# Two graph layers on eight cores: the last head's weights folded into the node gates, support sums moved ahead, one GpSimd addition less

## The chip, the cores and the metric

The kernel runs on the 8 cores of one Trainium2 chip, each with 512 of 4096 nodes as its own. There is no exchange between the cores. The metric is the device time of the slowest core in microseconds (us), as the median of several executions.

## What is computed

```
h = relu(layernorm(x));  x1 = x + gat0(h, adj)         # layer 0, one head
h = relu(layernorm(x1)); out = x1 + layer1(h, adj)     # layer 1, three heads

gat0:   hw = h @ W.T; score[i,j] = leaky(a_dst[i] + a_src[j]) on adj
        elu(softmax-like(score) @ hw)
layer1: A = adj without its diagonal
        edge = gru(A @ h, h, edge weights)
        per head o: hp = A @ (h @ W[o]); e = leaky([hp, 0] @ a[o])
                    agg[o] = softmax(e over A) @ h @ W[o]
        node = gru(mean over the 3 heads of agg[o], h, node weights)
        result = diag(adj) * (edge + node)
gru(x, h): r = sigmoid(x Wr + h Ur + b); z = sigmoid(x Wz + h Uz + b)
           n = tanh(x Wn + b + r * (h Un + b)); (1 - z) * n + z * h
```

The last line of the gru is computed as n + z * (h - n).

## The kernel before

**The head (until about 30 us).** For eight groups q of 512 nodes TensorE centers x (L1095), ScalarE applies relu (`copy(q)`, L487), TensorE multiplies with the weights (`products(q)`, L1104), and VectorE and ScalarE scale two tiles each out of PSUM (`keep(q)`, L740 and L494). Row variances go through three square roots on ScalarE (`root(b)`, L481), the last one over groups 5 to 7. Then a global maximum, `unread` matmuls (L1111) whose result nobody reads, exponentials, and a broadcast of factors (L1138). The SyncE queue loads the inputs and, behind them, `rows8(0)`, x in fp32 for a residual much later. The GpSimd queue loads the mask in groups of four tiles of 128 rows (`load_mask`, L407).

**Layer 0 (30 to 264 us).** Four column blocks c by 32 tiles j. ScalarE makes `rel` (L594), VectorE makes `w` (L886), TensorE multiplies eight 128-column pieces of it with `hx` (L1194). The work behind block c - 1 (drain, residual, layernorm, turned features, scores) lies between the tiles of block c.

**The seam (264 to 302 us).** The last block's chain has nothing to hide behind: drains, `score_parts(2)` (L859 to L866), residuals, layernorm on VectorE, norms on ScalarE (L556) and VectorE (L927, L931), then TensorE turns the last eight tiles (`turn_features(6)` and `(7)`, L1155), ScalarE and VectorE each copy one result out, and `scores(6)` and `scores(7)` (L1171) follow. `score_sums(c)` (L1214) is 64 matmuls over the mask; before the turn TensorE does those of c = 0, 1, 2 in one go, and after the scores that of c = 3. `support(n)` (L1227) does n of the 32 tiles of A @ h, two matmuls each; its 32 tiles are dealt out by hand as filler over this stretch and the first units of the next. Then the scores' maxima and exponentials go to and fro between TensorE and VectorE (L1253, L1258, L1261), and a further pass over the mask (L1267).

**The attention units (302 to 369 us).** 24 units n, eight per head. VectorE makes a unit's operands (L976, L986, L1000), ScalarE shifts four tiles of it (`weights(n)`, L646), TensorE does 32 matmuls (`attend(n)`, L1312). Between units: the edge gates after unit 8, node gate products with h after unit 16 (L1340, L1341, L1343), the turn of head 1's result after unit 21 (L1325, copied by ScalarE at L661), and the product of heads 0 and 1 with their weights after unit 22 (L1351). GpSimd finishes the edge cell with three operations (L470, L472, L474).

**The tail (from 369 us).** Head 2's result is divided (L1038), turned (L1356), copied (L682), multiplied with its weights (L1361), copied with a factor 1/3 (L685), and multiplied with the input matrices of the node gates (L1365, L1367, L1371). The sum of the edge and the node cell is formed on TensorE by transposing matmuls into PSUM (L1375, L1380, L1384). VectorE adds x1 and the result is stored.

Each engine works its instructions in the written order, so a waiting instruction holds back all behind it. Nothing but the semaphores orders the engines.

Of the kernel before, what the change touches and what calls it, by code (L numbers as in the profile page):

```python
# [40 lines left out]
def graph_layers(nc, x, x_t, adj_b, w0_pack, gat_w, gat_w_t, gat_a,  # L41
# [27 lines left out]
    with main:  # L69
# [34 lines left out]
        adj_in = [sem(f"adj_in{g}") for g in range(G1)]  # L104

# [65 lines left out]
        n_t, cell_n, y = temp[:, 4, :], temp[:, 5, :], temp[:, 7, :].rearrange("p (k f) -> p k f", f=F)  # L171
# [3 lines left out]
        we = [xg[:, 3 * k:3 * (k + 1), :] for k in range(2)]  # L175
        wn = [oe[:, 3 * k:3 * (k + 1), :] for k in range(2)]
# [59 lines left out]
        x1_over, h1_dve, last_copied = sem("c_x1_over_mean"), sem("c_h1_dve"), sem("d_last_copied")  # L236
# [63 lines left out]
        def at_es(b):  # L300
            return bank[2 + b][:, 0:2 * P]

        def at_in(b):
            return bank[(7, 1)[b]][:, 0:2 * P]

        def at_turn(b):
            return bank[(7, 0)[b]][:, 0:2 * P]

        def at_y(k):
            return bank[2 + k // 2][:, 2 * P + k % 2 * P:3 * P + k % 2 * P]  # L310
# [9 lines left out]
        def _(sp):  # L320
# [10 lines left out]
            rows8(0)  # L331
# [9 lines left out]
            sp.wait_ge(w_done, T // 2)  # L341
            factors(1)
# [52 lines left out]
            sp.dma_start(gw, gat_w.rearrange("h f g -> f h g")).then_inc(gw_in, 16)  # L395
# [6 lines left out]
        def _(pool):  # L402
            def load_mask(n):
# [13 lines left out]
            for n in range(G1):  # L417
# [54 lines left out]
            pool.tensor_tensor(cell_e, cell_e, zg, ALU.mult).then_inc(mixed, 1)  # L472
            pool.wait_ge(mixed, 2)
            pool.tensor_tensor(cell_e, cell_e, new, ALU.add).then_inc(cell_ready, 1)  # L474

        @block.scalar
        def _(act):
# [34 lines left out]
            root(2)  # L512
            copy(6)
            keep(4)
            copy(7)
# [152 lines left out]
            for n in range(NU):  # L668
# [9 lines left out]
                if n % GU == 6 and n > GU:  # L678
                    keep_agg(n // GU - 1)
# [3 lines left out]
            for b in range(2):  # L683
                act.wait_ge(es_done, b + 1)
# [751 lines left out]
```

## Time and profile before

| what | value |
|---|---|
| median of 3 executions | 385.06 us (384.78 to 386.25) |
| the profiled execution | 382.08 us, of which its slowest core's span is 380.3 us |
| spans of the eight cores in it | 376.3 to 380.3 us |
| busy share of the slowest core | TensorE 96%, VectorE 80%, ScalarE 73%, GpSimd 20% |
| mean granted TensorE clock of the cores | 0.986 to 1.000 |
| SBUF loads of the mask | 32 by GpSimd's queue, the DMA engines 94% busy from 45 to 290 us |

The span runs from a core's first to its last instruction. The time of an execution holds about 1.8 us around it. A TensorE matmul in fp32 is two records in the trace. A granted clock of 1.00 is 2.4 GHz and 0.50 is 1.2 GHz; a stretch between has some of both.

### The profile page before, as it was taken

Reading aid. Unit: us, or ns where it says so; the run is one execution under the profiler, and the core shown is the slowest. Engines: PE = TensorE matmul, PEld = TensorE weight load, DVE = VectorE, ACT = ScalarE, POOL = GpSimd, SP = SyncE. Lnnn points to the kernel's source line nnn. Section 1 sums busy time; section 2 is a strip of 40 time slices with the busy share of each in tenths; the row PEclk is TensorE's granted clock in tenths of the full one; section 3 lists DMA queues with packets and bytes.
Section 4 is the critical chain, followed back from the end, with each engine's and each line's share of the span. In section 5 each row is a group of like instructions: output and inputs, shape, how many; then the busy total and the mean of one; then the engine's idle time right before and its main releaser. Section 6 shows DMA issues by size and latency. Waiting matters only on the chain.

```text
span 380.3 us, 8646 instructions; the slowest of 8 cores (376.3 to 380.3 us)
## 1 busy us (share of the span) xinstructions
PE 366.7 (96%) x3611; PEld 331.3 (87%) x3611; DVE 302.7 (80%) x532; ACT 277.6 (73%) x365; POOL 74.5 (20%) x97
## 2 busy tenths in 40 slices
PE   7989999999999999999999999999899999999987
PEld 4779999999999999999999999998364678597975
DVE  2868777778998878899887899976832988999944
ACT  2568766765888968878987887993330697999963
POOL 1231010013010100401002000004100495445510
PEclk9999999999999999999999999999958999999999
DMA  7999999999999999999999999130968214323200
GB/s 204 283 116 85 84 85 112 85 85 85 108 82 110 83 130 116 85 88 94 109 123 120 89 86 81 16 112 19 399 153 235 44 32 63 57 43 58 43 2 28
DMA packets 29174, 38.35 MB, mean 101 GB/s; under 512 B 4144, under 2 KB 16848, under 8 KB 29136
## 3 DMA queue, kind: packets, MB, share of 16 engines
q0 software_dynamic: 16032, 23.88, 63.6%
q1 hardware_dynamic: 12960, 13.79, 13.8%
q8 instruction: 28, 0.46, 0.5%
q10 hardware_dynamic: 144, 0.13, 0.1%
q14 instruction: 10, 0.08, 0.1%
HBM read 78.39 MB, written 2.38 MB: 212 GB/s over the span
## 4 chain that ended last, share of the span: by engine, by line
PE 73%; DVE 11%; ACT 8%; DMA 3%; issue 3%; SPq 1%; POOL 0%; DVEq 0%; ACTq 0%
PE banks L1194 56%; PE banks L1312 5%; ACT mask L646 4%; DMA xs<-in_x 2%; DVE w L886 2%; DVE mask L1000 1%; PE banks L1214 1%; PE banks L1227 1%; PE banks L1155 1%; DMA mask<-full 1%; ACT rel L594 1%; PE banks L1171 1%; DVE stats L726 1%; DVE mask L986 1%; SPq L326 1%
## 5 line engine op out<-in xcount | busy, mean ns | idle before, releaser
L1194 PE MATMUL banks<-hx,w 128*128 128x129 f32 x2048 | 231.2, 275 | 0.6 <-DVE w L875 0.4
L1194 PEld LDWEIGHTS banks<-hx,w 128*128 128x128 f32 x2048 | 229.6, 192 | 1.4 <-DVE w L886 0.8
L886 DVE SCALAR_TENSOR_TENSOR w<-rel,scal,mask 128x1024 f32<-128x1024 f32 x127 | 162.6, 1293 | 31.9 <-PE banks L1194 26.3
L594 ACT ACTIVATE rel<-rrow,scal 128x1024 f32<-128x1024 f32 x96 | 117.1, 1235 | 25.0 <-DVE w L886 24.5
L646 ACT ACTIVATE mask<-mask,late 128x512 int16<-128x512 bf16 x94 | 58.6, 710 | 5.0 <-DVE mask L1000 4.5
L407 POOL DMA_DIRECT2D mask<-in_adj_b x32 | 23.1, 727 | 158.4 <-DMA mask<-in_adj_b 144.0
L1312 PEld LDWEIGHTS banks<-mask 128*128 128x128 bf16 x768 | 44.6, 98 | 8.9 <-issue 4.4
L1312 PE MATMUL banks<-mask 128*128 128x129 f16 x768 | 49.3, 221 | 1.9 <-ACT mask L646 1.8
L594 ACT ACTIVATE rel<-banks,scal 128x1024 f32<-128x1024 f32 x31 | 37.2, 1204 | 14.7 <-DVE w L886 14.7
L1000 DVE TENSOR_TENSOR mask<-m,est 128x2048 bf16<-128x2048 bf16 x23 | 29.0, 1261 | 0.0
L451 POOL COPY full<-late 128x4 f32<-128x4 f32 x24 | 20.2, 848 | 30.0 <-DVE late L966 28.7
L425 POOL TENSOR_TENSOR mask<-mask,off 128x1024 fp8e4<-128x1024 fp8e4 x4 | 9.1, 2280 | 68.6 <-DVE w L886 68.5
L986 DVE TENSOR_TENSOR mask<-full,mask 128x516 f16<-128x516 f32 x24 | 18.4, 767 | 2.6 <-DMA mask<-full 2.6
L1227 PE MATMUL banks<-mask,h 128*128 128x512 fp8e4 x64 | 17.9, 411 | 0.0
L457 POOL DMA_DIRECT2D mask<-full x22 | 11.7, 530 | 27.7 <-DVE full L976 27.2
L976 DVE TENSOR_TENSOR full<-mask,late 128x512 f32<-128x512 f32 x24 | 16.3, 682 | 0.0
L1214 PE MATMUL banks<-mask,cols 128*32 128x512 fp8e4 x256 | 15.7, 408 | 0.0
L1214 PEld LDWEIGHTS banks<-mask,cols 128*32 128x32 bf16 x256 | 7.0, 103 | 8.6 <-issue 1.9
L1104 PEld LDWEIGHTS banks<-w_all,h0t 128*128 128x128 f32 x64 | 9.2, 207 | 4.8 <-issue 2.9
L726 DVE BATCH_NORM_STATS2 stats<-xs 128x6 f32<-128x128 f32 x32 | 6.9, 279 | 6.3 <-DMA xs<-in_x 6.3
L1227 PEld LDWEIGHTS banks<-mask,h 128*128 128x128 f16 x64 | 6.2, 107 | 5.5 <-issue 1.5
L1095 PE MATMUL banks<-h,cmat 128*128 128x512 f32 x16 | 10.2, 725 | 0.6 <-DMA h<-in_x_t 0.6
(238 smaller groups left out, 270.4 us busy)
## 6 DMA issues: line engine op xcount, KB each, us to landing
mask<-in_adj_b POOLq DMA_DIRECT2D x32, 512.0 KB, 54.3
m<-mask POOLq DMA_DIRECT2D x4, 1024.0 KB, 7.4
mask<-full POOLq DMA_DIRECT2D x22, 129.0 KB, 2.3
h<-in_x_t SPq DMA_DIRECT2D x8, 256.0 KB, 7.4
xs<-in_x SPq DMA_DIRECT2D x8, 256.0 KB, 7.9
xg<-in_x SPq DMA_DIRECT2D x4, 512.0 KB, 14.3
mask<-h_d SPq DMA_DIRECT2D x4, 512.0 KB, 7.1
rrow<-r_d SPq DMA_DIRECT2D x3, 512.0 KB, 11.9
```

Source lines behind the costliest of these rows:

```text
L407: pool.dma_start(mask[:, c, g * JG1:(g + 1) * JG1, :].rearrange("p (h t) i -> p h (t i)", h=2), adj_b[c, g].rearrange("h p i -> p h i")).t ...
L451: pool.tensor_copy(full[:, n % FB, :, F], g_all[:, o, unit_rows(n)]).then_inc(column_ready, 1)
L594: act.activation(rel[:, k % 2, :], rrow[:, c % 2, :] if c else wide, ACT.Relu, bias=nes[:, j:j + 1], scale=es2[:, j:j + 1]).then_inc(rel_d ...
L646: act.activation(uw[:, row, :].bitcast(I16), uw[:, row, :], ACT.Relu, bias=kb[:, o, row:row + 1]).then_inc(va_done, 1)
L886: v.scalar_tensor_tensor(w[:, k % SLW, :], rel[:, k % 2, :], es[:, j:j + 1], mask[:, c, j, :], ALU.add, ALU.mult).then_inc(w_done, 1)
L976: v.tensor_tensor(full[:, n % FB, :, 0:F], h1f[:, unit_rows(n), :], g_all[:, o, unit_rows(n)].unsqueeze(2).to_broadcast([P, Q, F]), ALU.mu ...
L986: v.tensor_tensor(xh[:, 1, o, unit_rows(n), :], full[:, n % FB, :, :], xh[:, 0, o, unit_rows(n), :], ALU.subtract).then_inc(low_ready, 1)
L1000: v.tensor_tensor(uw[:, unit_rows(n), :], m16[:, unit_rows(n), :], nrow[:, o, :].unsqueeze(1).to_broadcast([P, Q, CW]), ALU.mult).then_inc ...
L1194: last = pe.matmul(acc[c % 2][it // PER][:, at:at + F1], w[:, k % SLW, it * P:(it + 1) * P], hx[:, j, 0:F1], start=j == 0 and it % PER == ...
L1214: last = pe.matmul(banks[32 * g:32 * (g + 1), b, :], cols[:, j, :], mask[:, k, j, i:i + CW], start=j == 0, stop=j == T - 1, tile_position= ...
L1227: last = pe.matmul(bank[2], h2[:, j, part, :], own[:, j, :], start=j == 0 and part == 0, stop=j == T - 1 and part == 1)
L1312: last = pe.matmul(acc2(o)[:, it // 2, it % 2, :], uw[:, j, it * P:(it + 1) * P], xh[:, part, o, j, :], start=j == 0 and it % 2 == 0 and p ...
```

## The change

It has these parts.

1. Head: `rows8(0)` is issued after tile 16 of layer 0 instead of ahead of it; the first mask group is loaded as two halves with a semaphore each; `root(2)` stands behind `copy(6)` and `keep(4)`; `unread(5)` becomes `unread(3)`.
2. Seam: `score_parts(2)` leaves VectorE's chain and stands behind the norms; both copies of the turned features are ScalarE's, ahead of a table load; the last scores have a PSUM bank of their own; `score_sums(2)` is moved behind the scores; nine support tiles are put ahead of the turn. In all 27 of 32 tiles are done before unit 0, where it was 15.
3. Units: head 2's weights are multiplied with the node gates' matrices into `folded` after unit 16, and copied by ScalarE after its unit 17. The turn of head 1 moves to behind unit 19, the product of heads 0 and 1 (two 512-wide fp32 matmuls) to behind unit 21, and its gate products (six, 256 wide) behind unit 22.
4. Tail: head 2's turned result goes straight into the gates through `folded`. The edge cell's last addition is left out on GpSimd; TensorE adds `new` by four more transposing matmuls.

```diff
@@ sync
-            rows8(0)
...
             sp.wait_ge(w_done, T // 2)
+            rows8(0)
...
-            for k in range(C1 - 1):
+            for k in range(C1 - 2):
                 sp.wait_ge(part_summed, k + 1)
                 h1_back(k)
...
+            sp.wait_ge(part_summed, C1 - 1)
+            h1_back(C1 - 2)
...
-            sp.dma_start(gw, gat_w.rearrange("h f g -> f h g")).then_inc(gw_in, 16)
+            sp.dma_start(gw[:, 0:H - 1, :], gat_w[0:H - 1].rearrange("h f g -> f h g")).then_inc(gw_in, 16)
+            sp.dma_start(gw[:, H - 1, :], gat_w_t[H - 1]).then_inc(gw_in, 16)
@@ gpsimd
+            def load_first():
+
+                for h, landed in ((0, first_in), (1, adj_in[0])):
+                    pool.dma_start(mask[:, 0, 2 * h:2 * h + 2, :].rearrange("p t i -> p (t i)"), adj_b[0, 0, h])\
+                        .then_inc(landed, 16)
...
-            pool.tensor_tensor(cell_e, cell_e, zg, ALU.mult).then_inc(mixed, 1)
-            pool.wait_ge(mixed, 2)
-            pool.tensor_tensor(cell_e, cell_e, new, ALU.add).then_inc(cell_ready, 1)
+            pool.tensor_tensor(cell_e, cell_e, zg, ALU.mult).then_inc(cell_ready, 1)
@@ scalar
-            root(2)
             copy(6)
             keep(4)
+            root(2)
             copy(7)
...
-            act.activation(warm[:, 1:2], b76[:, 0:1], ACT.Exp)
             keep_turned(NG - 2)
+            keep_turned(NG - 1)
             for half in range(2):
                 high(C1 - 1, half)
+            act.activation(warm[:, 1:2], b76[:, 0:1], ACT.Exp)
...
-                if n % GU == 6 and n > GU:
-                    keep_agg(n // GU - 1)
+                if n == GU + 6:
+                    keep_agg(0)
+                if n == 2 * GU + 1:
+                    act.wait_ge(es_done, 1)
+                    act.activation(folded.rearrange("p g f -> p (g f)"), bank[7][:, 0:3 * F], ACT.Copy, scale=1.0 / H)\
+                        .then_inc(n_ready, 1)
+                if n == 2 * GU + 4:
+                    keep_agg(1)
+                if n == 2 * GU + 6:
+                    act.wait_ge(es_done, 2)
+                    act.activation(n_two, bank[2], ACT.Copy, scale=1.0 / H).then_inc(n_ready, 1)
...
-            for b in range(2):
-                act.wait_ge(es_done, b + 1)
-                act.activation(n_t[:, side(b)], at_es(b), ACT.Copy, scale=1.0 / H).then_inc(n_ready, 1)
@@ vector
             for b in range(BANKS):
                 drain(C1 - 1, b)
-            score_parts(C1 - 2)
...
-            v.wait_ge(ht_turned, NG)
-            v.tensor_copy(turned_to(NG - 1), turn_bank(NG - 1)).then_inc(last_copied, 1)
+            score_parts(C1 - 2)
             low(C1 - 1, 0)
             score_parts(C1 - 1)
@@ tensor
-            unread(5, bank[7], ident)
+            unread(3, bank[7], ident)
...
-            for c in range(C1 - 1):
+            for c in range(C1 - 2):
                 score_sums(c).then_inc(part_summed, 1)
+            support(9)
             turn_features(NG - 2)
             turn_features(NG - 1)
             support(2)
             scores(NG - 2)
             scores(NG - 1)
-            support(2)
+            score_sums(C1 - 2).then_inc(part_summed, 1)
             score_sums(C1 - 1).then_inc(sums_done, 1)
...
-            support(1)
+            support(2)
             pe.wait_ge(dg_ready, 1)
...
-            support(1)
+            support(3)
...
-            support(1)
+            support(2)
...
-            support(4)
+            support(5)
...
                 attend(n)
-                if n < 6:
-                    support((15, 18, 21, 24, 27, 30, T)[n + 1] - (15, 18, 21, 24, 27, 30, T)[n])
+                if n < 2:
+                    support((27, 30, T)[n + 1] - (27, 30, T)[n])
...
+                    pe.wait_ge(gw_in, 32)
+                    pe.wait_ge(aggt_ready, 1)
+                    pe.matmul(bank[7][:, 0:3 * F], gw[:, H - 1, :], wn[0].rearrange("p g f -> p (g f)"),
+                              start=True, stop=True).then_inc(es_done, 1)
...
+                if n == 2 * GU + 3:
+                    pe.wait_ge(n_ready, 1)
+                    turn_agg(1)
+                if n == 2 * GU + 5:
                     pe.wait_ge(aggt_ready, H - 1)
                     for k in range(H - 1):
...
+                        last = pe.matmul(bank[2], gw[:, k, :], agg_t[k], start=k == 0, stop=k == H - 2)
+                    last.then_inc(es_done, 1)
+                if n == 2 * GU + 6:
+                    pe.wait_ge(n_ready, 2)
+                    for b in range(2):
+                        pe.matmul(at_r(b), wn[0][:, 0, :], n_two[:, side(b)], start=False, stop=False, skip_group_check=True)
+                        pe.matmul(at_in(b), wn[0][:, 2, :], n_two[:, side(b)], start=True, stop=False, skip_group_check=True)
+                        pe.matmul(at_z(b), wn[0][:, 1, :], n_two[:, side(b)], start=False, stop=False, skip_group_check=True)
...
-                pe.matmul(at_es(b), gw[:, H - 1, :], agg_t[H - 1][:, side(b)], start=False, stop=True,
-                          skip_group_check=True).then_inc(es_done, 1)
-            for b in range(2):
-                pe.wait_ge(n_ready, b + 1)
-                pe.matmul(at_r(b), wn[0][:, 0, :], n_t[:, side(b)], start=False, stop=True,
+                pe.matmul(at_r(b), folded[:, 0, :], agg_t[H - 1][:, side(b)], start=False, stop=True,
                           skip_group_check=True).then_inc(r_done, 1)
...
-            for k in range(Q):
-                pe.matmul(at_y(k), cell_e[:, k * P:(k + 1) * P], ident[:, :],
-                          start=k % 2 == 0, stop=False, skip_group_check=True)
+            for part in (new, cell_e):
+                for k in range(Q):
+                    pe.matmul(at_y(k), part[:, k * P:(k + 1) * P], ident[:, :],
+                              start=part is new and k % 2 == 0, stop=False, skip_group_check=True)
```

## Rows read from the trace of the kernel before

**Rows 1.** The cores' spans and mean granted clocks.

```profile
core 0: 378.9 us, clock 0.995
core 5: 380.3 us, clock 0.986
core 6: 376.3 us, clock 1.000
```

**Rows 2.** Timeline of core 5's head: start, us, engine, line, [idle before <-releaser].

```profile
20.50 0.21 ACT L481 ACTIVATE mv<-mv 128x12 f32<-128x12 f32 x1 [1.40 <-DVE mv L713]
...
21.25 2.17 PE L1104 MATMUL banks<-w_all,h0t 128*128 128x131 f32 x16 [0.49 <-ACT h0t L487]
...
25.41 1.38 PE L1111 MATMUL banks<-ident 128*128 128x128 f32 x10
...
28.86 0.75 DVE L875 SCALAR_TENSOR_TENSOR w<-rel,scal,mask 128x512 f32<-128x512 f32 x1 [1.25 <-DMA mask<-in_adj_b]
```

**Rows 3.** Timeline of core 5's seam, VectorE.

```profile
266.16 0.17 DVE L859 COPY scal<-banks 128x24 f32<-128x24 f32 x1
...
267.93 0.55 DVE L812 SCALAR_TENSOR_TENSOR oe<-oe 128x384 f32<-128x384 f32 x1
```

**Rows 4.** Timeline of the seam, core 5, TensorE.

```profile
276.55 1.30 PE L1155 MATMUL banks<-ident,rel 128*128 128x128 f32 x8 [2.25 <-ACT rel L556]
...
289.51 1.04 PE L1227 MATMUL banks<-mask,h 128*128 128x512 fp8e4 x4
```

**Rows 5.** Timeline of the seam, core 6, TensorE.

```profile
264.40 10.54 PE L1214 MATMUL banks<-mask,cols 128*32 128x512 fp8e4 x192
277.21 1.09 PE L1155 MATMUL banks<-ident,rel 128*128 128x128 f32 x8 [2.27 <-ACT rel L556]
278.14 1.03 PE L1227 MATMUL banks<-mask,h 128*128 128x512 fp8e4 x4
279.21 1.05 PE L1171 MATMUL banks<-wa,oe 128*128 128x3 f32 x8
...
285.77 1.04 PE L1227 MATMUL banks<-mask,h 128*128 128x512 fp8e4 x4
...
291.20 0.60 PE L1227 MATMUL banks<-mask,h 128*128 128x512 fp8e4 x2
292.08 1.97 PE L1267 MATMUL banks<-mask,cols 128*32 128x128 fp8e4 x128 [0.28 <-ACT cols L631]
```

**Rows 6.** Timeline of the seam, core 0, TensorE.

```profile
280.69 1.03 PE L1171 MATMUL banks<-wa,rel 128*128 128x3 f32 x8
...
282.76 5.27 PE L1214 MATMUL banks<-mask,cols 128*32 128x512 fp8e4 x64 [0.16 <-DVE cols L866]
```

**Rows 7.** Timeline of the units, core 6, ScalarE.

```profile
312.76 7.46 ACT L646 ACTIVATE mask<-mask,late 128x512 int16<-128x512 bf16 x12 [2.05 <-DVE mask L1000]
...
340.56 19.70 ACT L646 ACTIVATE mask<-mask,late 128x512 int16<-128x512 bf16 x32
360.17 0.58 ACT L661 ACTIVATE h<-banks 128x512 f32<-128x512 f32 x1
```

**Rows 8.** Timeline of the units, core 6, TensorE.

```profile
341.42 4.83 PE L1312 MATMUL banks<-mask 128*128 128x129 f16 x64 [0.55 <-ACT mask L646]
...
347.86 1.02 PE L1343 MATMUL banks<-h_t,oe 128*128 128x512 f32 x2
348.72 9.78 PE L1312 MATMUL banks<-mask 128*128 128x129 f16 x160
...
362.69 1.99 PE L1312 MATMUL banks<-mask 128*128 128x129 f16 x32
```

**Rows 9.** Timeline of core 5's tail, TensorE.

```profile
370.51 1.13 PE L1361 MATMUL banks<-h,cols 128*128 128x256 f32 x4
371.69 0.70 PE L1365 MATMUL banks<-h,oe 128*128 128x256 f32 x2
...
374.38 1.05 PE L1375 MATMUL banks<-ident,h 128*128 128x128 f32 x8
...
376.87 0.61 PE L1384 MATMUL banks<-ident,h 128*128 128x128 f32 x4
```

More of the change, by code:

```diff
@@ L416, in _ @@
             pool.wait_ge(x_in[NG - 2], 16)
-            for n in range(G1):
+            load_first()
+            for n in range(1, G1):
                 load_mask(n)
@@ L692, in _ @@
                 act.wait_ge(i_read, b + 2)
-                act.activation(new[:, side(b)], new[:, side(b)], ACT.Tanh, bias=bi[:, 1, 2:3]).then_inc(t_ready, 1)
+                act.activation(new_n[:, side(b)], new_n[:, side(b)], ACT.Tanh, bias=bi[:, 1, 2:3]).then_inc(t_ready, 1)
                 act.wait_ge(z_done, b + 2)
@@ L1070, in _ @@
                 v.wait_ge(r_ready, b + 2)
-                v.scalar_tensor_tensor(new[:, side(b)], bank[G_H][:, side(b)], bh[:, 1, 2:3], rg[:, side(b)],
+                v.scalar_tensor_tensor(new_n[:, side(b)], bank[G_H][:, side(b)], bh[:, 1, 2:3], rg[:, side(b)],
                                        ALU.add, ALU.mult).then_inc(hn_read, 1)
@@ L1074, in _ @@
                 v.wait_ge(hn_read, b + 2)
[L1075 removed]
+                v.tensor_tensor(new_n[:, side(b)], new_n[:, side(b)], at_in(b), ALU.add).then_inc(i_read, 1)
             for b in range(2):
                 v.wait_ge(t_ready, b + 2)
[L1078 removed]
+                step(v.tensor_tensor(cell_n[:, side(b)], h_t[:, side(b)], new_n[:, side(b)], ALU.subtract))
                 v.wait_ge(z_ready, b + 2)
@@ L1170, in scores @@
                     if q >= NG - 2:
-                        last = pe.matmul(p_s[:, at:at + H], turned_to(q)[:, k * P:(k + 1) * P], wa[:, :],
+                        last = pe.matmul(bank[5][:, at:at + H], turned_to(q)[:, k * P:(k + 1) * P], wa[:, :],
                                          start=True, stop=True)
@@ L1360, in _ @@
                 pe.wait_ge(aggt_ready, H + b)
-                pe.matmul(at_es(b), gw[:, H - 1, :], agg_t[H - 1][:, side(b)], start=False, stop=True,
-                          skip_group_check=True).then_inc(es_done, 1)
-            for b in range(2):
-                pe.wait_ge(n_ready, b + 1)
-                pe.matmul(at_r(b), wn[0][:, 0, :], n_t[:, side(b)], start=False, stop=True,
+                pe.matmul(at_r(b), folded[:, 0, :], agg_t[H - 1][:, side(b)], start=False, stop=True,
                           skip_group_check=True).then_inc(r_done, 1)
-                pe.matmul(at_in(b), wn[0][:, 2, :], n_t[:, side(b)], start=True, stop=True,
+                pe.matmul(at_in(b), folded[:, 2, :], agg_t[H - 1][:, side(b)], start=False, stop=True,
                           skip_group_check=True).then_inc(in_done, 1)
@@ L1379, in _ @@
                 for k in range(2 * b, 2 * b + 2):
-                    pe.matmul(at_y(k), new[:, k * P:(k + 1) * P], ident[:, :],
+                    pe.matmul(at_y(k), new_n[:, k * P:(k + 1) * P], ident[:, :],
                               start=False, stop=False, skip_group_check=True)
```

39 lines of the change are left out of this document (18 added, 21 removed).

## The prediction, made before the changed kernel ran

> **What bounds the kernel now.** I read the cores first [rows 1], since the time is that of the slowest. The reader is to see that cores doing the same work differ by 4 us, and that the longest span has the low clock. Then the chain of work that ended last, by line: the 2048 matmul records of layer 0 are 56% of it, with TensorE busy without a gap. The change touches nothing inside that stage. Behind it I went through the timelines, stage by stage, on core 5 (the slowest) and on core 6 (the undisturbed one), looking for which engine waits.
>
> In the head ScalarE is the late one: it stands 1.40 us in front of the third square root, `copy(6)` is queued behind it, and TensorE's last 16 products wait for that [rows 2].
>
> In the seam VectorE's chain decides when TensorE can turn the last features. TensorE has stood 2.25 us by then [rows 4, 5]. On core 6 the clock stays full, and from the turn's start to the first support tile behind the last `score_sums` it is 285.77 - 277.21 = 8.56 us [rows 5]. On core 5 the same work takes 289.51 - 276.55 = 12.96 us [rows 4], with a granted clock of 0.50 for most of it. So 4.4 us of core 5's span are the clock's. Core 0 keeps the clock over its gap but falls to 0.50 at about 282.7, behind the scores: its 64 sums take 5.27 us [rows 6] where core 6 needs 10.54 / 3 = 3.51 [rows 5]. It loses 1.6 to 1.8 us.
>
> In the units ScalarE is the pacemaker from about unit 5, after VectorE's chain has let it wait 2.05 us [rows 7]: 32 tiles in 19.6 us, 0.613 each, 2.45 us a unit. TensorE needs 9.61 / 5 = 1.92 us a unit when nothing holds it (five units, 160 matmuls in 9.78 us with the latency of the last [rows 8]). It waits for ScalarE until unit 16 ends, 0.55 us behind it. Then come the node gates' products, and from 346.1 to its last unit's end at 364.55 TensorE of core 6 has practically no gap: 2.6 of gates, seven units of 1.92, a turn of 0.44 and a product of 1.7 make 18.2 of 18.5 us. This is what I want the reader to see: behind unit 16 TensorE and ScalarE are both full.
>
> **The head.** `copy(6)` need no longer wait. Its input is centered by 19.0, so it runs from 19.1; the products that started at 21.25 [rows 2] start when the centering of group 7 ends, at 20.65. That is 0.6 us. `unread(3)` takes away four of ten records of 0.13, 0.5 us, of which the exponentials' own latency leaves 0.35. The rest of the chain to the first `w` follows. The mask was just in time: VectorE waited 1.25 us for it [rows 2]. A start 0.95 us earlier needs it earlier, and half a group instead of a whole one (groups land some 6 us apart, so 3 us) covers that. ScalarE's second half tile was the later release anyway, so this wait is worth nothing more. `rows8(0)`, moved past the head in SyncE's queue, is needed at block 1's sixth tile, 40 us after its new place. Sum: -0.95, between -0.3 (only the unread matmuls) and -1.2.
>
> **The seam at full clock.** `score_parts(2)` leaves the chain: 267.93 - 266.16 = 1.77 us earlier for the residuals [rows 3], so core 6 could turn at 275.44. TensorE by then: two `score_sums`, 7.03 from 264.40, to 271.4 [rows 5]; nine support tiles of 0.43 (four matmuls in 1.03 with their latency, 0.215 spacing), to 275.3. The gap is 0.15 us instead of 2.27. Then the turn 0.93, two support tiles 0.86, the scores 0.9 each [rows 5], `score_sums(2)` and `(3)` 7.03: 286.1, against 285.77 before. ScalarE's two copies in a row (0.6 each) end at 277.2, ahead of the second scores at 278.15, and the moved `score_parts(2)` and the copies' table load end before their users need them. So the seam loses 0.3 us at full clock: the gap was filled with more work (seven support tiles net, 3.0 us, and the 0.16 us wait) than it had room for. The support work put in is not on the path later, since in units 1 to 6 ScalarE and VectorE pace, so it gives nothing back there. Behind the seam `support(3)` ends at 291.20 + 1.29 = 292.5, and the mask pass that began at 292.08 [rows 5] begins 0.4 us late; the other added tiles fall in waits. Together +0.7, between +0.3 and +1.2.
>
> **The clock.** With the 2.25 us gap gone core 5 should keep 2.4 GHz. The slowest core is then core 0, 378.9 less its 1.6: 377.3, and 3.0 us of the maximum are gone. The low end is 0 (it falls anyway), the high end 4.4.
>
> The Trainium skill, "TensorE: Matmul & The Clock Gate", section "What's actually happening", has a block that sets the clock "based on how busy the PE has been recently". By the filled gap it gives the 3.0 us; by the scores, three-column matmuls that leave the array nearly empty, it would still fall, and core 0's row shows such a fall with only a 0.16 us wait near it. This is the slower rival below.
>
> **The units.** TensorE gets the folded product, 384 of 512 columns of 0.86 us (the start of L1343 to the next row [rows 8]), 0.65, and six gate products of 256 columns, 0.43 each, 2.6. The product of heads 0 and 1 costs the same 1.7 in either shape, and the turn only moves. ScalarE gets two copies at 0.5 (as L661, 0.47 to the next tile [rows 7]), and one wait: its tiles of unit 17 end at 347.9, while the folded product behind unit 16 and the h products ends at 349.4. It stands until 349.6. Behind its copy, tiles of units 18 and 19 come to 355.0, the turned copy and unit 20, 21 and 22 to 362.8. TensorE follows it at 0.55 us through units 18 to 21 (360.9), does the product (362.6), unit 22 (364.5), the six gate products (367.1) and unit 23 (369.05). Before, unit 23 ended at 362.69 + 1.86 = 364.55 [rows 8]. That is +4.5: 3.2 of work and 1.3 of gaps. ScalarE alone would end only 2.7 later, and unit 23's operands from VectorE are in time by 4 us. GpSimd's left-out addition (2.1 us) gives VectorE back some of what it lost beside it in units 22 and 23, which nothing waits for now. Low end +1.0 (ScalarE's two copies only), high end +5.
>
> **The tail.** The product with head 2's weights and the copy go: 371.69 - 370.51 = 1.18 us [rows 9]. The four added transposes of `new` are eight records like those of L1375, 0.11 each, 0.9. They stood against some slack: TensorE waited 0.16 and 0.1 before its last eight pairs. Counted out from the z gate's start at 372.34: 0.86, 1.78, 1.8, which is 376.8, and the last pair, begun at 376.87, ended at 377.33 [rows 9]. So -0.55; ends -0.3 and -1.2.
>
> **The sum.** -0.95 + 0.7 + 4.5 - 0.55 = +3.7 on a core whose clock doesn't fall in either kernel. The slowest core: 377.3 + 3.7 = 381.0 against 380.3, +0.7, so 382.8 for the profiled execution's 382.08. That execution is 3.0 us under the median of the runs shown. The profile of one execution can't say what the others lost. I add the difference: 385.06 + 0.8 = 385.9 us.
>
> **The rivals.** *The clock falls all the same*, in the scores, at the mostly idle stretch after them, or elsewhere. For it: core 0. Against it: core 6, which has the same scores and never falls. A late core with core 0's loss gives 387.5, with core 5's 390. It decides once any core that ends late loses over 1.1 us. 30%.
>
> *TensorE's additions in the units are hidden*, the other side: if TensorE is not full behind unit 16, because units run closer to ScalarE or the busy time is modelled too long, only ScalarE's copies (1.0 us) remain of the 4.5, and the result is -2.8, 382.3 us. For it: the profile's ends of matmuls are modelled. Against it: the starts are not, and 160 matmuls in 9.6 us follow one another. It decides when over 2.6 us of the 4.5 are covered. 18%.
>
> *The other executions lost more to the clock than the profiled one*, so a held clock is worth 4.4 or more instead of 3.0: 384 or less. For it: the median stands 3 us over the profiled time. 10%. The forecast itself, 384 to 387.5, has 42%.
>
> **The numbers.** A run of this kernel tells 0.5%, 1.9 us, from no change. Below 383.1: the second rival, and half of the third: 24%. Above 387.0: most of the first, and the forecast's upper edge: 32%. The range takes in 382 for a covered unit stage, and 389.3 for a clock that falls on a late core; 390 and over is left out.
>
> **What would show it.** Right: in the slowest core no stretch at 0.50 between 274 and 288; the turn about 2 us earlier after the sums' start with hardly a wait; the stretch from the folded product to unit 23's end 4 to 5 us longer, with a ScalarE wait of 1.6 us in front of the 384-wide copy; head 2's turned copy to the r gate in 0.4 us; VectorE's first `w` at 27.9. Wrong: a TensorE gap in units 20 to 23 as large as the added work, a VectorE wait for the first mask half, or a low clock after the scores. The prediction fails most easily on the clock, whose loss is of the size of all else together.

## The result and the profile after

| | before | after |
|---|---|---|
| median of 14 executions | 384.92 us | 388.18 us |
| ratio, 95% interval | | 1.0086 [1.0065, 1.0106] |
| profiled execution | 382.08 us | 386.47 us |
| its slowest core | core 5, 380.3 us | core 6, 384.7 us |
| ratio in the control, both kernels in one later job | | 1.0058 [1.0038, 1.0078] |

The change makes the kernel slower, by 0.6 to 0.9%, 2.2 to 3.3 us. The ratios leave out single executions in which four cores ran at a low clock throughout (411.83 us among the 14 after). The forecast was +0.8 us, with 387.0 us as the point from which it would count as slower. The time is inside the forecast's range and on the wrong side of that point. Its likeliest class was "no change".

**The cores** of the changed kernel, to be read against [rows 1]:

```profile
core 3: 382.3 us, clock 0.991
core 5: 383.2 us, clock 0.996
core 6: 384.7 us, clock 0.996
```

Core 5 has most of its clock back (0.986 before), and is 2.9 us longer all the same. Core 6 lost none before and hardly any after, so its 8.4 us are cost that the clock of the seam has no part in. That is more than twice the sum of +3.7.

**The stages.** I cut each core's span at five starts: of layer 0's first product, of the last block's score sums, of unit 0, of the node gates' products with h, and of head 2's first turn. Means over the eight cores in us, of the first profiles and of the controls' (both kernels profiled again in the same job):

| stretch | before | after | control before | control after |
|---|---|---|---|---|
| to the first product | 29.9 | 29.0 | 30.3 | 28.4 |
| layer 0, to the score sums | 234.3 | 236.5 | 234.3 | 235.2 |
| sums to unit 0, least and most | 33.4 to 37.9 | 34.2, all cores | 33.4 to 37.9 | 34.2, all cores |
| unit 0 to the h products | 48.3 to 48.7 | 48.3 to 48.6, three cores 50.1 to 50.3 | 48.3 to 49.0 | 48.4 to 48.6, three cores 50.1 to 50.3 |
| h products to the last turn | 19.6 | 24.0 | 19.6 | 24.0 |
| last turn to the end | 10.7 | 10.1 | 10.7 | 10.1 |

Four of the six rows are what the sum said (the first only in the first pair; in the controls the first product comes 1.9 us earlier, twice the sum's 0.95). Two it did not have: a unit stage 1.8 us longer on three cores, and a longer layer 0. In the first pair layer 0 took back more than the head gave: it ended 1.3 us later than before, in the controls 1.0 us earlier.

The seam's clock on core 5 between 278 and 287 us, before and then after (the number behind PE's, PEld's, DVE's, ACT's and POOL's busy times is the granted clock):

```profile
278.00:287.00 9.00, 9.00 (x52) 5.28 (x54) 2.63 (x7) 1.54 (x4) 0.00 (x0) 0.50 0.72 175
278.00:287.00 9.00, 9.00 (x145) 4.93 (x144) 2.59 (x7) 2.59 (x5) 0.00 (x0) 1.00 0.87 213
```

**The head** of core 6 after, against [rows 2]:

```profile
20.98 0.21 ACT L488 ACTIVATE mv<-mv 128x12 f32<-128x12 f32 x1 [0.46 <-DVE mv L726]
20.89 2.01 PE L1119 MATMUL banks<-w_all,h0t 128*128 128x131 f32 x16
...
28.23 0.75 DVE L892 SCALAR_TENSOR_TENSOR w<-rel,scal,mask 128x512 f32<-128x512 f32 x1 [0.83 <-ACT rel L592]
```

The releaser of the first `w` is what to read: it was the mask, now it is ScalarE's `rel`, on all eight cores. The half group arrives in time. [rows 2] are another core's, so the times are compared as means over the cores: the last 16 product records start 0.6 us earlier (0.9 in the controls), where 0.6 was worked out, and the first `w` 0.9 us earlier (1.9 in the controls).

**The seam** of core 6, TensorE, against [rows 5]:

```profile
266.19 7.09 PE L1227 MATMUL banks<-mask,cols 128*32 128x512 fp8e4 x128
273.22 4.06 PE L1240 MATMUL banks<-mask,h 128*128 128x512 fp8e4 x18
277.23 1.09 PE L1170 MATMUL banks<-ident,rel 128*128 128x128 f32 x8
...
280.80 7.09 PE L1227 MATMUL banks<-mask,cols 128*32 128x512 fp8e4 x128
287.82 1.04 PE L1240 MATMUL banks<-mask,h 128*128 128x512 fp8e4 x4
```

The turn has no bracket any more: nothing waits in front of it. It comes 277.23 - 266.19 = 11.04 us after the first sum, where [rows 5] have 12.81. Up to the first support tile behind the last sums it is 21.63 us against 285.77 - 264.40 = 21.37.

**The units and the tail** of core 6, TensorE, against [rows 8] and [rows 9]:

```profile
345.88 4.83 PE L1326 MATMUL banks<-mask 128*128 128x129 f16 x64 [0.55 <-ACT mask L654]
...
352.33 1.02 PE L1357 MATMUL banks<-h_t,oe 128*128 128x512 f32 x2
353.19 0.81 PE L1360 MATMUL banks<-oe,cols 128*128 128x384 f32 x2
353.83 6.28 PE L1326 MATMUL banks<-mask 128*128 128x129 f16 x96
...
365.33 1.94 PE L1370 MATMUL banks<-h,cols 128*128 128x512 f32 x4
367.10 1.98 PE L1326 MATMUL banks<-mask 128*128 128x129 f16 x32
368.92 0.65 PE L1375 MATMUL banks<-h,oe 128*128 128x256 f32 x2
...
371.56 1.99 PE L1326 MATMUL banks<-mask 128*128 128x129 f16 x32
374.55 0.77 PE L1382 MATMUL banks<-ident,h 128*128 128x128 f32 x4 [1.00 <-DVE h L1053]
375.46 0.70 PE L1387 MATMUL banks<-h,xg 128*128 128x256 f32 x2
```

Starts give the added work: the folded product 353.83 - 353.19 = 0.64 us, the six gate products 371.56 - 368.92 = 2.64. The stretch is 24.0 us instead of 19.6. ScalarE in the same place, against [rows 7]:

```profile
345.02 7.46 ACT L654 ACTIVATE mask<-mask,late 128x512 int16<-128x512 bf16 x12
354.04 0.49 ACT L690 ACTIVATE xg<-banks 128x384 f32<-128x384 f32 x1 [1.55 <-PE banks L1360]
354.42 7.45 ACT L654 ACTIVATE mask<-mask,late 128x512 int16<-128x512 bf16 x12
```

It stands 1.55 us for the folded product, which TensorE reaches only behind two units (4.83 us) and 2.6 us of gate products with h, and which itself takes 0.64. And in the first units, on three cores, it stands longer than the 2.05 us of [rows 7]:

```profile
317.23 7.46 ACT L654 ACTIVATE mask<-mask,late 128x512 int16<-128x512 bf16 x12 [3.92 <-DVE mask L1015]
```

### The profile page after: what moved, and what is told of

The parts are those of the page before. It is cut to its first block, busy times and chain, and to the rows that moved or that the text cites. A ratio compares the mean times of both kernels' runs of the same rounds, so it can differ in the third digit from the quotient of the medians.

```text
span 384.7 us, 8668 instructions; the slowest of 8 cores (381.3 to 384.7 us)
## 1 busy us (share of the span) xinstructions
PE 368.0 (96%) x3621; PEld 332.5 (86%) x3621; DVE 301.8 (78%) x531; ACT 278.6 (72%) x366; POOL 72.1 (19%) x97
## 3 DMA queue, kind: packets, MB, share of 16 engines
HBM read 78.39 MB, written 2.38 MB: 210 GB/s over the span
## 4 chain that ended last, share of the span: by engine, by line
PE 68%; ACT 9%; DVE 8%; DMA 8%; issue 3%; SPq 2%; another core or an unknown queue 1%; POOL 0%; DVEq 0%
PE banks L1207 51%; ACT mask L654 7%; DMA mask<-in_adj_b 5%; DVE w L903 4%; PE banks L1227 4%; PE banks L1326 3%; DMA xs<-in_x 2%; PE banks L1240 2%; DVE mask L1015 1%; PE banks L1170 1%; DMA mask<-full 1%; SPq L325 1%; SPq L326 1%; DVE mask L1001 1%
## 5 line engine op out<-in xcount | busy, mean ns | idle before, releaser
L903 DVE SCALAR_TENSOR_TENSOR w<-rel,scal,mask 128x1024 f32<-128x1024 f32 x127 | 164.7, 1313 | 34.0 <-PE banks L1207 15.1
L1326 PEld LDWEIGHTS banks<-mask 128*128 128x128 bf16 x768 | 45.9, 100 | 14.3 <-issue 8.9
L1326 PE MATMUL banks<-mask 128*128 128x129 f16 x768 | 52.1, 225 | 6.2 <-ACT mask L654 5.9
L415 POOL DMA_DIRECT2D mask<-in_adj_b x31 | 22.1, 721 | 148.0 <-DMA mask<-in_adj_b 148.0
L1001 DVE TENSOR_TENSOR mask<-full,mask 128x516 f16<-128x516 f32 x24 | 17.5, 731 | 4.3 <-DMA mask<-full 4.3
L1240 PE MATMUL banks<-mask,h 128*128 128x512 fp8e4 x64 | 15.5, 380 | 0.0
L1227 PE MATMUL banks<-mask,cols 128*32 128x512 fp8e4 x256 | 14.2, 379 | 0.0
```

Source lines behind the costliest of these rows:

```text
L415: pool.dma_start(mask[:, c, g * JG1:(g + 1) * JG1, :].rearrange("p (h t) i -> p h (t i)", h=2), adj_b[c, g].rearrange("h p i -> p h i")).t ...
L903: v.scalar_tensor_tensor(w[:, k % SLW, :], rel[:, k % 2, :], es[:, j:j + 1], mask[:, c, j, :], ALU.add, ALU.mult).then_inc(w_done, 1)
L1001: v.tensor_tensor(xh[:, 1, o, unit_rows(n), :], full[:, n % FB, :, :], xh[:, 0, o, unit_rows(n), :], ALU.subtract).then_inc(low_ready, 1)
L1227: last = pe.matmul(banks[32 * g:32 * (g + 1), b, :], cols[:, j, :], mask[:, k, j, i:i + CW], start=j == 0, stop=j == T - 1, tile_position= ...
L1240: last = pe.matmul(bank[2], h2[:, j, part, :], own[:, j, :], start=j == 0 and part == 0, stop=j == T - 1 and part == 1)
L1326: last = pe.matmul(acc2(o)[:, it // 2, it % 2, :], uw[:, j, it * P:(it + 1) * P], xh[:, part, o, j, :], start=j == 0 and it % 2 == 0 and p ...
```

## The experiments

Each ratio is against the kernel before, run in the same job on one chip. There were three such jobs, in which the kernel before had medians of 383.3, 383.2 and 383.4 us. The controls come first, since the other ratios are to be read against them and not against 1.0086; they ran in the second job.

**Both kernels again, unchanged.**

> The kernel before once more, unaltered, profiled in the same job. Sums to unit 0 33.4 us on a core with a full clock and up to 37.9 on one without, on at least half of the cores over 34.5; layer 0 234.0 to 234.9. If the mask's pace swallows the earlier start of the changed kernel, the end of layer 0 lies at most 0.5 us from that of the changed one, though the start lies 1.2 us later.

> The changed kernel once more, unaltered, so that its stages are read on the same chip in the same hour as the next three. If the 2.4 us that layer 0 was longer in its first profile are the mask's lateness through rows8(0), they come back; if they were that execution's fortune, layer 0 is 234.5 to 235.9 us as in the run with the load at the head. Sums to unit 0 34.2, products with h to the last turn 24.0, tail 10.1 on every core whose clock stays full.

Measured: before 1.0002 [0.9982, 1.0021], after 1.0058 [1.0038, 1.0078], 385.15 us. The loss stands, a third smaller. In the profiles the slowest cores are 382.0 and 382.7 us: +0.7, which is the forecast's figure, and still the ratio of all runs says +2.2. One profile of each kernel isn't enough to judge the maximum over eight cores. The cores of before, in this job:

```profile
core 0: 381.9 us, clock 0.986
core 3: 382.0 us, clock 0.987
core 5: 380.8 us, clock 0.986
core 6: 376.7 us, clock 0.995
```

Three cores have a mean clock of 0.986 or 0.987 here, as three had in the first profile (cores 1, 2 and 5; [rows 1] show the last). In both profiles these three took 37.8 to 37.9 us from the sums to unit 0. Core 6 lost 0.8 us over the seam here and none in [rows 1].

**The residual's rows back at the head.** The first after profile had layer 0 longer by 2.2 us, and `rows8(0)` is one DMA of the change that runs beside it.

```diff
+            rows8(0)
...
             sp.wait_ge(w_done, T // 2)
-            rows8(0)
```

> The changed kernel with one thing undone: rows8(0), the 512 KB load of x, is issued at the end of the head again. Theory A (the load in the middle of layer 0 is what makes the mask late): the mask group that lands at 77.4 to 80.1 us in the changed kernel lands at 76 to 78 again, layer 0 (first product to first score sum) takes 234 to 235 us instead of 235.0 to 237.9, and the time falls by 1.5 to 2.5 us against the changed kernel, to a ratio of about 1.003 to the kernel before. Theory B (the mask transfers' own pace holds layer 0, and the earlier start only runs into it): the load merely moves its cost to the front, layer 0 stays at 236 to 237 us, and the ratio stays at 1.007 to 1.010. Theory C (the longer layer 0 was the fortune of one profiled execution): as B in the ratio, but with layer 0's length scattered without regard to the load.

Measured: 1.0050 [1.0027, 1.0072]. Layer 0 has 235.1 us, the control with the load in its new place 235.2. This theory falls: the moved load costs nothing that can be seen, and of the 2.2 us more than half were that execution's own. Two of the cores (0 and 1) show where the clock can still fall with the new seam: it is at 0.50 for 3.4 us from 289.3 and 290.0, in the mostly idle stretch behind the twelve-column matmuls, not in the scores. They take 35.8 us from the sums to unit 0, 1.6 more than the others.

**The head and the seam without the rest** (parts 1 and 2 of the change).

```diff
             copy(6)
             keep(4)
+            root(2)
...
             for c in range(C1 - 2):
                 score_sums(c).then_inc(part_summed, 1)
+            support(9)
```

> The kernel before with the head and the seam of the change, but its own units, GpSimd work and tail: nothing folded, no early gate products. If the units' cost is TensorE's 3.2 us and 1.3 us of gaps, less 0.5 in the tail, this is 3.7 to 4.0 us faster than the changed kernel: a ratio of 0.998 to 1.000 to the kernel before, and 19.6 us from the products with h to the last turn, not 24.0. The rival, that the additions lie beside other work, wants a ratio of 1.006 or more here, and the same 24 us from some other cause.

Measured: 0.9956 [0.9930, 0.9983], 381.01 us, lower than the 0.998 to 1.000 expected; the stretch of 19.6 us is as expected. Half of the change is a gain of 0.44%; the units and the tail are what turns it. But two of its cores also have the long unit stage (49.9 and 50.2 us), so that doesn't come from the folding.

**The folded product ahead of the products with h** (and removed from its place behind them).

```diff
                     pe.wait_ge(wn_in, 32)
+                    pe.wait_ge(gw_in, 32)
+                    pe.wait_ge(aggt_ready, 1)
+                    pe.matmul(bank[7][:, 0:3 * F], gw[:, H - 1, :], wn[0].rearrange("p g f -> p (g f)"),
+                              start=True, stop=True).then_inc(es_done, 1)
                     pe.wait_ge(r_ready, 1)
...
```

> The changed kernel with the folded product issued ahead of the node gates' products with h, so that it ends 2.6 us earlier. My theory: ScalarE's wait of 1.55 us in front of the 384-wide copy vanishes, and TensorE's gaps behind it (1.0 to 1.3 us over units 18 to 21) with it: from the start of unit 17 on 1.0 to 1.3 us less, a ratio of 1.005 to 1.006. The rival, that TensorE's own work alone makes the 4.4 us: the wait vanishes and the last turn comes at the same distance, ratio 1.009.

Measured: 1.0013 [0.9986, 1.0040], 0.45% under the control. Core 3, TensorE and then ScalarE:

```profile
347.85 0.86 PE L1353 MATMUL banks<-oe,cols 128*128 128x384 f32 x2
348.55 0.59 PE L1358 MATMUL banks<-h_t,oe 128*128 128x256 f32 x2
...
367.20 1.99 PE L1326 MATMUL banks<-mask 128*128 128x129 f16 x32
370.19 0.77 PE L1382 MATMUL banks<-ident,h 128*128 128x128 f32 x4 [1.00 <-DVE h L1053]
```

```profile
342.33 7.45 ACT L654 ACTIVATE mask<-mask,late 128x512 int16<-128x512 bf16 x12
349.68 0.48 ACT L690 ACTIVATE xg<-banks 128x384 f32<-128x384 f32 x1
350.05 7.46 ACT L654 ACTIVATE mask<-mask,late 128x512 int16<-128x512 bf16 x12
```

The copy has no bracket: ScalarE's wait is gone with the same work on both engines. From the folded product to the turn it is 370.19 - 347.85 = 22.34 us; with the product behind, 24.0. So the order alone is worth 1.7 us, and the expectation had the size too small. What is left over the kernel before, 22.3 - 19.6 = 2.7, is under the 3.3 of added TensorE work: the ends of the units had some 0.6 us of slack.

**22 instead of 27 support tiles ahead of unit 0.** The five are taken from the four places behind the maxima and exponentials.

```diff
-            support(3)
+            support(1)
...
-                if n < 2:
-                    support((27, 30, T)[n + 1] - (27, 30, T)[n])
+                if n < 6:
+                    support((22, 24, 26, 28, 30, 31, T)[n + 1] - (22, 24, 26, 28, 30, 31, T)[n])
```

> The changed kernel with 22 instead of 27 support tiles ahead of unit 0, ten left between the units 0 to 5. Theory: the seam from the first score sum to unit 0 takes 33.6 to 33.8 us instead of 34.2, since the added tiles behind the exponentials are gone, and TensorE has no idle stretch of 4 us at units 4 and 5, so its clock stays full there; ScalarE, which paces the units, is not held by the support tiles, so unit 0 to the products with h stays at 48.3 to 48.5 us where VectorE's wait for the half tiles is the short one. In all 0.4 to 0.6 us faster: 1.0075. The rival: the low clock in units 5 to 7 is what made three cores 1.8 us longer there, and the run gains 1.5 us or more.

Measured: 1.0049 [1.0023, 1.0076], which can't be told from the control. The stages say more than the time: sums to unit 0 takes 33.7 us on all cores, 0.5 less, and unit 0 to the h products at most 48.7. No core has the long stage. The slowest, core 2, had lost its time in layer 0, 236.9 us.

The rival in the expectation, that a low clock makes the long cores long, can be read from the profiles. In the runs with the new seam whose support tiles end with unit 1, TensorE runs out of filler at units 4 and 5, and its clock is at 0.50 for 3.4 or 6.8 us somewhere between 312 and 323 us on 42 of 56 cores; on the other 56 cores of all runs it never is there. Core 3 of the changed kernel, where TensorE waited 4.22 us for ScalarE until 315.71 and the clock fell at 314.0:

```profile
314.00:320.00 6.00, 4.29 (x41) 4.32 (x42) 6.00 (x8) 5.16 (x9) 3.35 (x5) 0.50 0.25 41
```

All the long cores are among the 42. But the other 27 take 48.3 to 48.7 us, no more than cores with a full clock, and one of them had it low for 6.8 us (core 3 of the run with the folded product ahead). So the low clock goes with the wait there and is not what costs the time.

**The seam alone, the head alone, the units with the tail alone** (part 2, part 1, parts 3 and 4 of the change) split the loss three ways; each diff shows a few lines of its part.

```diff
-            score_parts(C1 - 2)
...
-            for c in range(C1 - 1):
+            for c in range(C1 - 2):
                 score_sums(c).then_inc(part_summed, 1)
+            support(9)
```

> The kernel before with the seam of the change alone. Theory: on a core with a full clock the stretch from the first score sum to unit 0 grows from 33.43 to 34.22 us, but no core has the 35 to 37.9 us that a fallen clock makes of it in the kernel before, so the slowest core gains 2.0 to 3.0 us and the kernel 1.5 to 2.5: ratio 0.994 to 0.996. Rival: the seam's own 0.8 us longer way is all there is, ratio 1.002.

Measured: 0.9951 [0.9932, 0.9969], 381.06 us. All eight cores take 34.2 us from the sums to unit 0.

```diff
             copy(6)
             keep(4)
+            root(2)
...
-            unread(5, bank[7], ident)
+            unread(3, bank[7], ident)
```

> The kernel before with the head of the change alone. Theory: layer 0 starts 1.2 to 1.9 us earlier and takes 0.9 us longer, for the mask's transfers don't come earlier; the end of layer 0 is 0.4 to 1.0 us earlier, ratio 0.997 to 0.999. If the mask's pace were nothing, layer 0 would keep its 234.3 us, ratio 0.996.

Measured: 0.9986 [0.9962, 1.0010], no difference that can be told. The first product starts at 28.5 us on average, 1.6 us earlier than in the other two runs of this job; layer 0 then takes 235.5 where those have 234.9 and 234.8.

```diff
+                if n == 2 * GU + 6:
+                    pe.wait_ge(n_ready, 2)
+                    for b in range(2):
+                        pe.matmul(at_r(b), wn[0][:, 0, :], n_two[:, side(b)], start=False, stop=False, skip_group_check=True)
```

> The kernel before with the folding, the early gate products, GpSimd's left-out addition and the new tail, and nothing else of the change. Theory: 24.0 us instead of 19.6 and 10.1 instead of 10.7, +3.8 us in all: ratio 1.010. It also tells whether the longer stretches of 50.2 us from unit 0 to the products with h, seen on 11 of 40 cores with the new seam and on none of 16 before, come with the seam (none here) or with the units (some here).

Measured: 1.0123 [1.0076, 1.0171], 387.15 us, of six executions only. The stages give 24.0 and 10.1 us as in the whole change. The three parts add up to -0.49 - 0.14 + 1.23 = +0.60%; the control of the whole has +0.58%. That they agree so well is luck as much as proof, as the last of them alone is known to half a per cent; by the stages it should be 3.85 us, 1.0%.

**GpSimd does its addition again.**

```diff
+            pool.tensor_tensor(cell_e, cell_e, new, ALU.add).then_inc(cell_ready, 1)
...
-            for part in (new, cell_e):
...
+            for k in range(Q):
+                pe.matmul(at_y(k), cell_e[:, k * P:(k + 1) * P], ident[:, :],
+                          start=k % 2 == 0, stop=False, skip_group_check=True)
```

> The changed kernel with GpSimd's third operation of the edge cell back and without the four added transposing matmuls. Theory: the last turn to the end takes 9.6 us instead of 10.1, for the tail is TensorE's there; GpSimd's 2.1 us lie under units 21 to 23, slow VectorE down beside them and hold nobody; products with h to the last turn stay 24.0. Ratio 0.001 to 0.0015 lower than the changed kernel's. Rival: VectorE's slower units 22 and 23 reach ScalarE, and the 24.0 us grow.

Measured: 1.0039 [1.0019, 1.0058]. The last stretch is 9.6 us instead of 10.1, the one before it stays at 24.0. TensorE of core 2:

```profile
374.55 1.05 PE L1399 MATMUL banks<-ident,h 128*128 128x128 f32 x8
375.44 0.61 PE L1404 MATMUL banks<-ident,h 128*128 128x128 f32 x4
376.05 0.71 PE L1408 MATMUL banks<-ident,h 128*128 128x128 f32 x4
376.60 0.61 PE L1404 MATMUL banks<-ident,h 128*128 128x128 f32 x4
377.05 0.61 PE L1408 MATMUL banks<-ident,h 128*128 128x128 f32 x4
```

Eight records in 375.44 - 374.55 = 0.89 us stand where the change has 16 in 1.78 (core 2 again: 375.90 to 377.68). Up to the last row it is 377.05 - 374.55 = 2.50 us against 3.12, so of the 0.9 saved 0.3 comes back as short gaps. So the addition on TensorE costs 0.5 us in the tail, and that on GpSimd costs nothing: it lies under units with time to spare.

**The factor columns of units 4 to 7 by VectorE**, on the kernel before. In the first units GpSimd copies four numbers a row into `full` and issues the transfers of the other halves behind them. On core 6 of the control of before:

```profile
301.98 0.53 POOL L457 DMA_DIRECT2D mask<-full  x1 [0.49 <-POOL full L451]
302.51 6.28 POOL L451 COPY full<-late 128x4 f32<-128x4 f32 x1
308.73 0.53 POOL L457 DMA_DIRECT2D mask<-full  x1
```

The copy takes 6.28 us where its neighbours take 0.2 to 1.6, and holds the transfer behind it. It ends at 308.79; VectorE, busy without a pause until then, had run out of work at 308.74.

```diff
+                if FB <= n < 2 * FB:
+                    return
...
+                if FB <= n < 2 * FB:
+                    step(v.tensor_copy(full[:, n % FB, :, F], g_all[:, o, unit_rows(n)]))
                 v.tensor_tensor(full[:, n % FB, :, 0:F], h1f[:, unit_rows(n), :],
```

> The kernel before with one thing altered in the units: the four-element factor columns of units 4 to 7 are written by VectorE instead of GpSimd, whose copy took 6.28 us there while VectorE ran without a pause, and held back the half transfer of unit 5 behind it in GpSimd's order. Theory: the transfer of unit 5 is issued when its operand is ready, VectorE's wait of 2.4 us for it and ScalarE's of 2.05 in front of unit 5 vanish, unit 0 to the products with h takes 46.3 to 46.6 us instead of 48.3, less 0.15 us a column if VectorE paces; ratio 0.995. Rival: another GpSimd instruction is starved in its place (the DMA issues themselves), and nothing changes.

Measured: 0.9956 [0.9938, 0.9973], 381.72 us. Unit 0 to the h products takes 47.0 us on all cores, 1.5 less than in the control where 1.7 to 2.0 were expected. ScalarE of core 2:

```profile
302.72 15.11 ACT L648 ACTIVATE mask<-mask,late 128x512 int16<-128x512 bf16 x24 [0.86 <-DVE mask L1004]
```

24 tiles without a wait between them, where [rows 7] have one of 2.05 us. All eight cores are within 0.05 us of each other in this stage.

**The best version**: head and seam of the change, the units and the tail of before, 22 support tiles ahead of unit 0, the factor columns on VectorE. The diff is against the run with the head and the seam.

```diff
...
-                if n < 2:
+                if n < 6:
...
+                if FB <= n < 2 * FB:
+                    step(v.tensor_copy(full[:, n % FB, :, F], g_all[:, o, unit_rows(n)]))
```

> Head and seam of the change without folding, 22 support tiles ahead of unit 0, and the factor columns of units 4 to 7 on VectorE. From the stages: layer 0 ends as in the changed kernel, 33.7 us to unit 0, 46.3 to 46.6 to the products with h, 19.6, and 10.7. That is 2.0 to 2.5 us under the run with head and seam alone, a ratio of 0.989 to 0.991 to the kernel before.

Measured: 0.9867 [0.9835, 0.9898], 378.05 us, of four executions, faster than both kernels and a little below the 0.989 to 0.991 expected. Its cores lie between 373.3 and 376.0 us, all at a clock of 0.995 or more; unit 0 to the h products takes 46.6.

## Why the prediction came out as it did

**The head, -0.95: right at its own place, and half lost behind it.** In the controls the first product starts 30.3 - 28.4 = 1.9 us earlier, and the end of layer 0 comes 0.97 us earlier. Layer 0 took back the rest. VectorE's waits for the mask on core 0, the control of before and then that of after:

```profile
DVE w L886 <- DMA mask<-in_adj_b: 3.3, 3, 1.5
DVE w L875 <- DMA mask<-in_adj_b: 2.5, 1, 2.5
```

```profile
DVE w L903 <- DMA mask<-in_adj_b: 11.4, 11, 2.6
```

(In all, times, longest.) The prediction asked whether the mask is there for the first `w`, and it is: 2.5 us of waiting are gone. It did not ask the same of the groups behind it. The earlier start comes back as waits further on: 3 of them became 11. Core 0 shows it most clearly. Over all profiles VectorE waits behind its first `w` for 3.2 us a core with the old head (40 cores) and 6.4 with the new one (72), and layer 0 takes 234.6 and 235.5 us. The first profile of the changed kernel has both at their most, 10.3 and 236.5. So the longer layer 0 goes with the waits, but no run altered them alone, and that they cause it is argued. As a whole the head is worth 0.14% or nothing (the head alone).

The change to `unread(3)` has a price that the prediction did not ask for. On 3 of the 72 cores with the new head the clock is at 0.50 from 25.3 or 25.8 us for 3.4 us, and the first product comes 0.7 to 1.2 us later than on the mean core of its run; on none of the 40 with `unread(5)`.

**The seam at full clock, +0.7: right.** Gap gone, turn 1.77 us earlier after the sums, 21.63 against 21.37 us through the last sums (+0.26, worked out +0.3), 34.22 against 33.42 to unit 0: +0.80. That the support tiles put there don't pay back later is right too; with five fewer the stretch is 0.5 shorter, at no loss.

**The clock, -3.0: right in its mechanism.** Over all kernels profiled, 29 of 40 cores with the old seam took longer than its undisturbed 33.4 us, ten of them 37.8 (+4.4), and 6 of 72 with the new one. By where the clock first fell, the 29 are 19 in or just behind the gap (276.8 to 279.3 us), five behind the scores (281.3 to 282.7) and five later, where maxima and exponentials go to and fro (289.1 to 290.5). With the new seam the first two kinds are gone and only the third is left, worth 0.8 to 1.6 us. The seam alone gains 1.9 us though it costs 0.8 on each core. All executions agree: a mean clock of 0.988 or less stands on 54 of 224 cores of the kernel before in the job of the controls, and on 1 of 80 of the changed one. So the rival in which the clock falls in the scores is out: with the gap in front of them filled, their 1.8 us of three-column matmuls were followed by no fall. The rival also named a fall elsewhere. There is one, in the units, and it costs nothing that can be seen (the run with 22 tiles, above). The rule of the Trainium skill, "TensorE: Matmul & The Clock Gate", section "What's actually happening", that the clock goes by how busy TensorE has been recently, agrees with the gap of 2.25 us: with it 24 of 40 cores fell before 283 us, without it none of 72.

**The units, +4.5: right, +4.4.** Work 3.3 us (worked out 3.2), ScalarE's wait 1.55 (1.6). The moved product shows what was chosen badly: 1.7 of the 4.4 us come from putting the folded product behind the products with h, and not from the folding. The second rival, TensorE's additions hidden, is out: their cover is 0.6 us, not 2.6.

**The tail, -0.55: right, -0.55.** Inside it, the four transposes take 0.5 of the 1.1 that the shorter chain gives.

**What failed is the last step: the sum for the slowest core, +0.7.** The four terms for an undisturbed core add up to -0.97 + 0.80 + 4.40 - 0.55 = +3.68 in the controls, against +3.7. From there I subtracted the clock's 3.0 from the maximum as if the cores had no other spread in the new kernel. What it was worth can be read from all executions of the control job. Cores with a mean clock of 0.999 or more took 376.7 us before and 380.9 after on average, +4.2. The slowest core took 381.3 and 383.4, so it stood 4.6 us above them before and still 2.4 after: 2.1 us came off the maximum, not 3.0. With the seam alone, in its own job, 3.1 came off (from 4.7 to 1.6). So the 3.0 was right for the clock by itself, and the other parts of the change brought a spread of their own. That the time still fell inside the range is owed to the range's width. Two things were missing.

*A new wait at unit 5*, on about a third of the cores (15 of 48 in the runs with both head and seam and the support tiles drawn out of units 2 to 5). Core 6, VectorE and then GpSimd:

```profile
315.36 0.70 DVE L1001 TENSOR_TENSOR mask<-full,mask 128x516 f16<-128x516 f32 x1 [4.26 <-DMA mask<-full]
```

```profile
304.88 6.28 POOL L460 COPY full<-late 128x4 f32<-128x4 f32 x1
311.10 0.53 POOL L466 DMA_DIRECT2D mask<-full  x1
```

VectorE waits 4.26 us for the half that GpSimd's queue had to send; in the control of before it is 2.38. The slow copy of 6.28 us is in both kernels, and the transfer behind it is issued 10.7 us after unit 0's start in both. It lands 2.3 us later before, and 4.2 on this core. These cores lose 1.8 us, and where one of them ends last, the maximum has it: core 6 here (384.7), cores 1 and 6 in the control (382.7 and 382.1, the rest 379.4 to 382.1). With head and seam alone, additive parts would give -0.63%; the run has -0.44%, and its interval takes in both. No profile of the seam alone, the head alone or the units alone has the wait, but each is eight cores, and at one core in three the seam alone would miss it by chance in about one profile of twenty. Whether it takes the head and the seam together, and why some cores escape, stays open. Spreading the support tiles over six units removed it in one profile but didn't move the time by more than the intervals can tell, so its price in the median is not shown.

*Layer 0's 0.9 us* (2.2 in the first pair), above. Its ends lie 3.0 us apart over the cores of the changed kernel in the control job, 1.6 before. Core 0, also at 382.1, has no long unit stage but the latest of these ends.

The chances gave 44% to no change and 32% to slower; the mechanism that I tied "slower" to, a clock that falls in the scores, did not happen. It was slower by another way: small losses that hit the maximum over eight cores one by one.

## What to carry to other kernels

When a disturbance that hits some cores is removed, don't subtract its whole size from the slowest core: look for what else spreads the cores, since the next such thing decides; here 2.1 of 3.0 us were got. An operation that feeds a waiting engine goes ahead of the work that nobody waits for; here that order was worth 1.7 us with nothing added or removed. Work on the engine that is full (TensorE behind unit 16) is paid in full, so moving a small matrix product out of the tail pays only if what is left in front is shorter than what was taken out behind.

## What the runs showed of the hardware

- GpSimd's copy of 128x4 numbers took 0.20 us in one place and 6.28 us in another, in each profiled kernel that has it there. The long one ended within 0.1 us of the moment when VectorE, which had run one operation on another, fell idle (308.79 and 308.74). That VectorE's operations held it is read from this and not tested by itself. Moving four such copies to VectorE gained 0.44%.
- A pause of 2.25 us in front of the turn was followed by a granted clock of 0.50 on some cores and not on others, within one execution and with the same work [rows 4, 5]. Filled, the stretch from the sums to unit 0 varied by 0.03 us between the undisturbed cores.
